# State products on 64 tokens instead of 32 in six of eight groups, in a float32 linear-attention transformer on TensorE

### What is the reference?

```python
def _favor_phi(x, omega):
    x = x * D_HEAD ** (-0.25)
    u = jnp.einsum('bhsd,dm->bhsm', x, omega)
    nrm = 0.5 * jnp.sum(x * x, axis=-1, keepdims=True)
    phi = jnp.concatenate([jnp.exp(u - nrm), jnp.exp(-u - nrm)], axis=-1)
    return phi * M_FEAT ** (-0.5)
...
    # _causal_linear_attention(Qp, Kp, V), in chunks of 128 tokens, 16 heads, 16 features, 8 values
    kv = jnp.einsum('bhclm,bhcld->bhcmd', Kc, Vc)
    ksum = Kc.sum(axis=3)
    kv_pre = jnp.cumsum(kv, axis=2) - kv
    ks_pre = jnp.cumsum(ksum, axis=2) - ksum
    scores = jnp.where(mask, jnp.einsum('bhcim,bhcjm->bhcij', Qc, Kc), 0.0)
    num = jnp.einsum('bhcij,bhcjd->bhcid', scores, Vc) + jnp.einsum('bhcim,bhcmd->bhcid', Qc, kv_pre)
    den = scores.sum(-1) + jnp.einsum('bhcim,bhcm->bhci', Qc, ks_pre)
    out = num / (den[..., None] + ATT_EPS)
...
    for l in range(6):          # out starts as layernorm(x)
        a = attention(phi(q), phi(k), v) @ Wo[l] + bo[l]
        h1 = _layer_norm(out + a, g1[l], be1[l])
        y = relu(h1 @ W1[l] + bf1[l]) @ W2[l] + bf2[l]
        out = _layer_norm(h1 + y, g2[l], be2[l])
...
    result = x + out + quantised(layernorm(x), weight_q, weight_scale) + bias
```

### Which lines change?

A step gets a number `wide`. In `attend`, a group is one chunk position cp and one half g of the heads; each half m of attention has four groups, so a step has eight. The first `wide` of them multiply 64 tokens at once in two 64-wide column tiles, the others 32 tokens in four 32-wide tiles as before. `wide` is 6 as a rule, one more in steps that transpose an input block, two more in steps with the quantised parts, at most 8, one less in the last steps, and 0 in the first two steps with attention. Two waits that follow from earlier ones are left out: that of the second projection, and `state_ready` in the second half of attention.

```diff
--- before.py
+++ after.py
@@ -173,6 +173,11 @@
                 self.pre, self.f, self.a, self.b, self.c = unit(2, NB), unit(1), unit(0), unit(-1), unit(-2)
                 self.more = self.c is not None and self.c < U - NB
 
+                self.wide = 6 + (self.pre is not None) + 2 * (self.quant(4) is not None) - (i >= U - NB + 2)
+                if i < 3:
+                    self.wide = (0, 0, 6)[max(i, 0)]
+                self.wide = min(self.wide, 8)
+
             def quant(self, k):
 
                 e, off = divmod(self.i - 2 - k, 5)
@@ -291,10 +296,11 @@
             def project(f, j):
                 if f % NB == 0 and j == 0:
                     pe.wait_ge(s["weights_loaded"], 16 * LOADS * (f // NB + 1))
-                if f < NB:
-                    ck.wait("x0_dim", f, 1, 1)
-                else:
-                    ck.wait("xdim_stored", f - NB, 1, 1)
+                if j == 0:
+                    if f < NB:
+                        ck.wait("x0_dim", f, 1, 1)
+                    else:
+                        ck.wait("xdim_stored", f - NB, 1, 1)
                 mm(bank("qk"[j], f)[:, :], weights(f, (W_Q, W_K)[j]), x_dim[:, f % NB, :], start=True, stop=True)\
                     .then_inc(s["projected"], 1)
 
@@ -372,20 +378,24 @@
                                       vbd[:, a % 2, n, head:head + 2, :], start=True, stop=True, tile_position=(0, 32 * t))
                 last.then_inc(s["kv_ready"], 1)
 
-            def attend(a, m):
-                ck.wait("state_ready", a, 1, 1)
+            def attend(a, m, wide):
+                if m == 0:
+                    ck.wait("state_ready", a, 1, 1)
+                else:
+                    ck.wait("att_ready", a, 2, 1)
                 ck.wait("pw_ready", a, 8, 4 * m + 4)
-                if m:
-                    ck.wait("att_ready", a, 2, 1)
                 for cp in range(2):
                     for g in range(NG):
-                        for t in range(4):
-                            n, i = 2 * m + t // 2, t % 2
-                            tok = n * P + HC * cp + 32 * i
+
+                        size = HC if 2 * cp + g < wide else 32
+                        for t in range(P // size):
+                            tok = t * size % HC
+                            n = 2 * m + t * size // HC
                             at = (cp * H + 8 * g) * D1
-                            mm(B[32 * t:32 * t + 32, at:at + 8 * D1], feat[:, a % 2, 0, g, tok:tok + 32],
+                            mm(B[size * t:size * (t + 1), at:at + 8 * D1],
+                               feat[:, a % 2, 0, g, n * P + HC * cp + tok:n * P + HC * cp + tok + size],
                                st[:, 2 * n + cp, g, :], start=(cp == 0 and g == 0), stop=False,
-                               tile_position=(0, 32 * t), skip_group_check=True)
+                               tile_position=(0, size * t), skip_group_check=True)
                 for head in range(H):
                     g, row, e = head // 8, head % 8 // 2, head % 2
                     for t in range(4):
@@ -475,7 +485,7 @@
                 if e is not None:
                     transpose_quantised(e)
                 if g.a is not None:
-                    attend(g.a, 0)
+                    attend(g.a, 0, min(g.wide, 4))
                 if g.b is not None:
                     transpose_z("z1", g.b, z1, "z1_ready", "z1_transposed")
                 if g.f is not None:
@@ -485,7 +495,7 @@
                     hidden(g.b, 0)
                     hidden(g.b, 1)
                 if g.a is not None:
-                    attend(g.a, 1)
+                    attend(g.a, 1, max(g.wide - 4, 0))
                 if g.b is not None:
                     hidden(g.b, 2)
                     hidden(g.b, 3)
```

### What did one profiled run look like?

How to read it: one execution, slowest core, us unless ns; L and a number is a source line. 1 busy time by engine, 2 the same in 40 slices (tenths; PEclk the granted TensorE clock), 3 DMA queues, 4 the chain that set the end, 5 groups by cost and what they waited for, 6 DMA issues and landing times.

```text
span 2402.1 us, 139549 instructions
## 1 busy us (share of the span) xinstructions
PE 2212.0 (92%) x63104; PEld 1655.6 (69%) x63104; DVE 1714.8 (71%) x5548; ACT 1220.8 (51%) x2033; POOL 927.8 (39%) x1025
## 2 busy tenths in 40 slices
PE   5989999999999999999999999999999899999996
PEld 3667677667776767676676767776767676776764
DVE  4777777767777767676766777777777777767675
ACT  3545554545555455545555454555555555454542
POOL 3554654333434343424343433333333343332324
PEclk9999999999999999999999999999999999999999
DMA  3000000010000010000001000001000000100101
GB/s 74 21 13 21 12 21 8 4 33 4 13 4 12 4 34 4 13 4 13 3 8 29 12 4 13 4 8 29 13 4 13 3 13 4 30 25 27 30 21 28
DMA packets 52829, 37.90 MB, mean 16 GB/s; under 512 B 2960, under 2 KB 50704, under 8 KB 52240
## 3 DMA queue, kind: packets, MB, share of 16 engines
q1 hardware_dynamic: 52240, 28.99, 4.3%
HBM read 20.59 MB, written 8.39 MB: 12 GB/s over the span
## 4 chain that ended last, share of the span: by engine, by line
PE 91%; issue 6%; DVE 2%; ACT 1%; POOL 0%; DMA 0%; SPq 0%; POOLq 0%; ACTq 0%
PE G L434 16%; PE G L424 16%; PE B L394 9%; PE X L356 9%; PE X L319 9%; PE G L298 7%; PE B L386 5%; PE G L411 4%; PE G L418 4%; PE G L330 4%; PE G L338 3%; PE B L371 3%; PE G L404 2%; DVE pw L623 1%; ACT relu L540 0%
## 5 line engine op out<-in xcount | busy, mean ns | idle before, releaser
L623 DVE TENSOR_TENSOR pw<-X,cst 128x512 f32<-128x512 f32 x768 | 473.8, 679 | 175.7 <-PE X L356 175.7
L524 ACT ACTIVATE feat<-X 128x512 f32<-128x512 f32 x384 | 198.3, 602 | 568.3 <-PE X L319 568.3
L434 PE MATMUL G<-w,relu 128*128 128x128 f32 x3072 | 397.5, 283 | 9.7 <-issue 8.9
L434 PEld LDWEIGHTS G<-w,relu 128*128 128x128 f32 x3072 | 360.3, 192 | 53.5 <-issue 47.5
L424 PE MATMUL G<-h_dim,w 128*128 128x512 f32 x768 | 382.3, 620 | 13.8 <-issue 2.6
L540 ACT ACTIVATE relu<-G,vec 128x512 f32<-128x512 f32 x384 | 263.9, 688 | 223.8 <-PE G L424 213.6
L779 POOL TENSOR_TENSOR vep<-mv,cst 128x4 f32<-128x4 f32 x224 | 45.8, 204 | 827.0 <-DVE mv L611 826.6
L394 PE MATMUL B<-vbd,pw 128*32 128x18 f32 x24576 | 259.7, 186 | 81.3 <-issue 81.2
L615 DVE TENSOR_SCALAR z<-t,mv,rstd 128x128 f32<-128x128 f32 x768 | 213.7, 342 | 153.5 <-POOL rstd L781 153.5
L806 POOL TENSOR_TENSOR hs<-z,r 128x512 f32<-128x512 f32 x96 | 122.3, 1274 | 480.9 <-DVE z L615 480.9
L394 PEld LDWEIGHTS B<-vbd,pw 128*32 128x32 f32 x24576 | 243.7, 109 | 87.7 <-issue 87.5
(11 more groups left out here) (69 smaller groups left out, 3372.3 us busy)
## 6 DMA issues: line engine op xcount, KB each, us to landing
xin<-in_x SPq DMA_DIRECT2D x16, 256.0 KB, 3.2
xe<-in_x SPq DMA_DIRECT2D x16, 256.0 KB, 3.1
result<-res SPq DMA_DIRECT2D x16, 256.0 KB, 2.4
xin<-result SPq DMA_DIRECT2D x16, 256.0 KB, 3.7
result<-x_tok SPq DMA_DIRECT2D x16, 256.0 KB, 2.9
w<-in_W SPq DMA_DIRECT2D x12, 256.0 KB, 4.4
r<-in_rows SPq DMA_DIRECT2D x6, 448.0 KB, 3.5
w<-in_Wq SPq DMA_DIRECT2D x6, 64.0 KB, 2.2
```

The lines of the kernel that those rows point to most:

```text
L434: last = mm(to[:, n * P:(n + 1) * P], relu[:, k, n * P:(n + 1) * P], weights(c, W_2 + k * P), start=(k == 0), stop=(k == FB - 1))
L623: v.tensor_tensor(pw[:, m, row, :].rearrange("p (a t) -> p a t", a=8), X[:, row, :].rearrange("p (a t) -> p a t", a=8), cst[:, C_CAUSAL:C_ ...
```

### How fast was the old version?

| | |
|---|---|
| time, median of 3 runs | 2412.84 us (2410.79 to 2419.35) |
| the profiled execution's own time | 2403.87 us |
| its span | 2402.1 us |
| granted TensorE clock, mean of the span | 0.993 |
| TensorE matmul busy (PE) | 2212.0 us, 92% |
| TensorE weight load busy (PEld) | 1655.6 us, 69% |
| VectorE busy (DVE) | 1714.8 us, 71% |
| ScalarE busy (ACT) | 1220.8 us, 51% |
| GpSimd busy (POOL) | 927.8 us, 39% |

### What happened to the run time?

The edit saved 5.3% of the run time.

The changed kernel takes 2283.96 us, median of 4 runs (2283.47 to 2288.69); the kernel before took 2411.82 us, median of 4 (2409.01 to 2419.35). The ratio is 0.947, 95% interval 0.9445 to 0.9495, so it is faster by 5.3%. The execution that was profiled has a span of 2286.9 us, against 2402.1 us before.

A forecast was written before the change was run, and what follows sets the result against it. TensorE was taken to set the end, busy 92% of the span, with about 119 us idle for issue. Sum: 2413 - 119 + 12 + 5 = 2311; predicted 2308 us, range 2280 to 2350.

The forecast's parts named there:

- two stalls 127 matmuls apart: First two stalls, after products 80 and 39 of the masked scores (L394): about 256 instructions with weight loads, each a fetched block's end.
- Steps of 1,280: Removing 48 instructions of state products and two waits from about 1,338 makes steps 1,280 long, so the phase stays.
- the third step's place: Block ends, near products 74 and 26 of L394 without stall, move a few instructions later; nearly all 119 us should go.
- The strongest other side: Fixed phase puts two ends inside one half's L394 every step: 96 times 1.87 us, 2474 us; chance of slower 0.07.
- the rule: At block ends in TensorE's stream: a block seems to want some 3.2 us after the preceding block began.
- idle for issue, 119 less 12 that stay: TensorE's waits for issue, mostly before L394: nearly all 119 us goes; first steps, weight loads and drift keep 12.
- wider products: State products (L386), half as many, twice as wide: about the same time, 0 to +0.1 us a step, +5 in all.
- other idle: Idle elsewhere: less of it was expected to be small, with no figure in the sum.

The follow-up runs named there:

- run 15: Not a run number: "that run" is the changed kernel with all eight groups wide in both early steps, 2583.27 us; 15 counts stretches at 1.2 GHz.

### Why was the prediction right, and where its reason failed?

**The time and its cause.** The forecast was 2308 us, 2280 to 2350, faster with 0.88; measured were 2283.96 us. The main cause of the measured gain is that TensorE's instruction stream comes in blocks of 256, that all its idle for nothing but issue stands at the ends of them, and that with steps of about 1,280 instructions those ends stay near places of the step where it hardly ever does. That the next block has come too late is shown by the packets of the instruction queue: every one of 961 stalls in eight traces ends 1.16 to 1.68 us after the landing of its block's packet. Idle for issue fell from 119.3 to 5.0 us, by 114.3 us where the two profiled spans are 115.2 us apart. That the phase does it, and not fewer or wider products, is shown by the kernel with its first two steps alone altered, 128 instructions shorter: 2583 us, slower than the kernel before by 7%. With 128 instructions added at its very start instead, where TensorE waits anyway, it took 2575 us. With all groups wide and a step no longer 1,280 long, it took 2354 us, though it had 1,272 instructions less; with the two dropped waits as the only change, 2429 us.

**Blocks of 256.** The prediction read this from two stalls 127 matmuls apart. It held: in eight traces all 961 stalls stand within three instructions of the start of a block, with 192 instructions in the first block and 256 in each later one. The Trainium skill says the same ("Runtime: NRT & Kernel Launch", section "Instruction fetch mechanics"): instruction memory is refilled in 16 KiB blocks, 256 instructions; the profile has 7.86 MB in 480 packets, 16.4 KB each. The page also calls the cost of crossing a block mostly hidden. By that rule the change would have given nothing; the trace of before disagrees with 119 us, and for the changed kernel, with 5.0 us, it is nearly true.

**Steps of 1,280.** The prediction took 48 instructions and two waits off a step of 1,338 and wrote 1,280, but that sum gives 1,288. The 1,338 was read rightly, in one of the first steps, which also transpose an input block; there seven groups change, 56 instructions go, and of the two dropped waits one was an instruction, so such a step has 1,281. Of the 95 distances from a step to the next 54 went from 1,329 instructions to 1,280, and 35 of the others are 1,279, 1,281 or 1,282. So the result held, by a sum that does not give it: with the phase moved on purpose, the stall came after product 93 three steps in a row. The small differences add up, and in the changed kernel the end in the first half drifts from product 89 of the masked scores in the fourth step to between 56 and 64 late in the run.

**Which phase.** The prediction took the third step's place from the trace of before, where no stall was, and moved it by a few instructions. In that step the ends fall at products 76 and 26 of the masked scores before and at 94 and 51 after, so they moved by 18 and 25 products; the changed kernel has no stall there either, and its ends in that step are 3.7 to 5.4 us apart. The strongest other side, a bad phase in every step for 2474 us, was real, though it had one stall a step and the runs have more: with 48 matmuls fewer in the first two steps, which puts the ends 96 instructions later in every step, the kernel took 2469 us, and with 64 fewer, 128 instructions later, 2583 us with 253 stalls. So the gain hung on the phase, and the number 1,280 alone does not give it.

**What failed: the reason why that phase is good.** The prediction said that a block needs some 3.2 us from the end before, and that two ends inside one half cost 1.87 us each step. With the ends 64 instructions later, by 32 matmuls fewer in the first step with attention alone, 53 ends came less than 3.2 us after the one before, only 4 of them stalled, and the kernel took 2294 us. With them 128 later the idle was 229 us in 253 stalls, and 122 of these came where the distance was 3.2 us or more; 88 us stood before the products of keys and values (L377), where in one case two ends lay some 3.9 us apart and the rule has no stall. The forecast of the time survived because the changed kernel's phase was read off the trace and not from the rule. In its place the traces show packets that come one at a time: in all eight, one starts 2.28 us or more after the last has landed and 3.23 us or more after it started, which is near the 3.2 us of the prediction; but stalled blocks' packets often start later than that, 3.8 us after the last landing in the median. How far ahead a block is asked for, and what holds its packet back, stays open.

**The size.** The forecast of 2308 us is 24 us above the measured time, and it came so near because two wrong terms nearly cancelled, which is luck. Against the two profiled spans, 115.2 us apart:

| term | forecast us | shown us |
|---|---|---|
| idle for issue, 119 less 12 that stay | -107 | -114.3 |
| wider products | +5 | +25.7 |
| what a stall costs beyond its idle: overlap lost ahead of it | 0 | -17.5 |
| the same: lower clock | 0 | -10.7 |
| other idle | 0 | +1.6 |

The wider products are the term that was mis-sized. In the kernel before, every half without idle took 0.524 us from the first state product to the first product with the masked scores. In the changed kernel 110 halves took 0.651 us and 78 took 0.675 us, 0.27 us a step where 0 to 0.1 us was assumed: a wide matmul took 0.651 us / 16 = 40.7 ns, two narrow ones for the same 64 tokens 2 x 0.524 us / 32 = 32.8 ns. The term that was left out is that a stall costs more than its idle. TensorE's busy time is 2.5 us less in the changed kernel, though the wider products add 25.7 us to it, so 28.2 us went elsewhere. How these divide is an estimate from the traces. The matmul ahead of a stall is counted busy to its end, some 0.17 us longer than where the next one follows at once, 19.9 us in all before and 2.4 us after; and TensorE was busy for 27.3 us at 1.2 GHz before and for 5.9 us after, of which half is lost, 13.7 and 3.0 us. The two differences, 17.5 and 10.7 us, make up the 28.2 us. The remaining 13 us of the gain lie between the profiled executions and the medians: before's was 8 us quicker than its median, the changed kernel's 5 us slower.

### What carries over to other kernels?

Where an engine's idle has no releaser and stands in the densest stretch of small instructions, number its records: if the stretches lie multiples of 256 apart, as in all eight kernels here, and end just after a packet of the instruction queue has landed, blocks of instructions come late. What helped here was to move the block ends to slow stretches; fewer instructions alone did not, as the kernel with 1,272 less was 70 us slower. A loop that is unrolled to a multiple of 256 instructions fixes the phase, for good or bad: here 2284 or 2583 us with nearly the same work. So it has to be set and measured at several phases, and every later edit ahead of the loop or in it sets it anew. And a step's cost is better read from one start to the next than from busy time: by the busy time of their line the wider products cost 13.2 us (149.1 against 135.9), by starts 25.7 us.

### What did the runs show of the hardware?

128 instructions added at the start, almost wholly within a wait for the first input, cost 292 us, and 128 taken out of the first two steps cost 299 us.

In all eight traces a packet of the instruction queue took 0.88 to 1.91 us, and no block began sooner than 1.16 us after its packet had landed.

A stall can also cost clock. In the run with both early steps wide, TensorE waited 2.11 us before L377 and then ran L444 slowly; windows of that stretch (us, busy and number by engine, granted clock, DMA share, GB/s):

```profile
1104.80:1107.80 3.00, 0.89 (x72) 0.73 (x64) 2.91 (x10) 0.58 (x1) 1.22 (x2) 1.00 0.03 8
1107.80:1111.50 3.70, 3.70 (x21) 3.66 (x22) 3.30 (x11) 0.00 (x0) 0.00 (x0) 0.60 0.02 4
1111.50:1114.00 2.50, 2.37 (x54) 1.69 (x61) 0.43 (x2) 0.00 (x0) 1.91 (x2) 0.91 0.00 0
```

The granted clock went from 1.00 to 0.60 of 2.4 GHz over 3.7 us, so for most of them it was at 1.2 GHz. The timeline of the same stretch:

```profile
1107.71 0.22 PE L377 MATMUL B<-vbd,ktok 128*32 128x36 f32 x1 [2.11 <-issue]
1107.86 3.20 PE L444 MATMUL G<-w,relu 128*128 128x128 f32 x16
1110.85 1.58 PE L336 MATMUL G<-w,x_dim 128*128 128x128 f32 x8
```

L444's 16 matmuls took 3.20 us, against 2.05 us at full clock, and L336's 8 took 1.58 against 1.06. In that run 15 of the 17 stretches at 1.2 GHz begin within a stall of 1.5 us or more or less than 2 us after it; most of the 50 stalls that long are followed by none.

```profile
PE 2272.8 (88%) x60676; PEld 1692.8 (66%) x60676; DVE 1705.6 (66%) x5548; ACT 1223.6 (48%) x2033; POOL 927.2 (36%) x1025
```

Over that run TensorE was busy 2272.8 us against 2209.5 in the changed kernel, so of its 283 us longer span 63 us are busy time. Estimated as above, some 40 of these are matmuls ahead of a stall that nothing overlaps (42.0 us against 2.4), and 24 are the lower clock (53.9 us busy at 1.2 GHz against 5.9, half of it lost).
